# Vision tower with a top-k expert layer: table rows written from the LN2 stage, and the experts' down products in plain fp32 with output dims on partitions

**Profiler page.** One profiled execution on the slowest core, in us unless ns is written; L12 is line 12 of the kernel. 1 busy time (PEld: TensorE's weight loads), 2 busy tenths in 40 slices (PEclk: granted clock), 3 DMA queues, 4 the chain that ended last, 5 costly groups with the idle time before them and its releaser, 6 DMA issues. The chain is left out here.

```text
span 657.0 us, 12849 instructions
## 1 busy us (share of the span) xinstructions
PE 573.9 (87%) x4582; PEld 495.6 (75%) x4582; DVE 414.9 (63%) x816; ACT 329.6 (50%) x785; POOL 335.9 (51%) x197
## 2 busy tenths in 40 slices
PE   4999879999999999989009979999999999999980
PEld 4888546777777765768008977999999999999980
DVE  2345456777777774957003652888888888888840
ACT  4665234454544443662002323776766767776740
POOL 4666044442234712341001262588888888888744
PEclk9999979999999999999555998999999999999995
DMA  7449100000000000002120115466666777776221
GB/s 266 138 130 339 67 0 1 1 1 1 0 0 0 0 2 0 1 28 55 40 27 21 29 33 171 152 168 167 166 164 168 187 194 193 195 186 169 37 18 13
DMA packets 51938, 58.00 MB, mean 88 GB/s; under 512 B 35648, under 2 KB 44288, under 8 KB 49856
## 3 DMA queue, kind: packets, MB, share of 16 engines
q1 hardware_dynamic: 17600, 49.57, 22.8%
q0 software_dynamic: 34304, 7.99, 9.0%
HBM read 50.23 MB, written 7.06 MB: 87 GB/s over the span
## 5 line engine op out<-in xcount | busy, mean ns | idle before, releaser
L1497 POOL DMA_INDIRECT y_out<-f_y,f_ids_out x48 | 114.0, 2376 | 28.8 <-issue 16.0
L899 POOL DMA_INDIRECT got<-table,ids x48 | 88.8, 1850 | 33.0 <-issue 16.5
L344 POOL TENSOR_TENSOR b_kblk<-b_kT,s_headmask 96x1536 f32<-96x1536 f32 x15 | 41.7, 2781 | 86.5 <-ACT b_kT L517 86.5
L1310 PE MATMUL psum<-d_hi,f_hid_hi 128*87 128x192 f32 (+1 forms) x288 | 73.3, 254 | 0.0
L1310 PE MATMUL psum<-d_lo,f_hid_hi 128*87 128x192 f32 (+1 forms) x288 | 72.5, 252 | 0.0
L1310 PE MATMUL psum<-d_hi,f_hid_lo 128*87 128x192 f32 (+1 forms) x288 | 72.3, 251 | 0.0
L1284 PE MATMUL psum<-f_x_hi,gu_hi 128*128 128x260 f32 x192 | 64.3, 335 | 0.7 <-ACT f_gate L1376 0.7
L1434 DVE TENSOR_TENSOR gu_lo<-gu_raw,gu_hi 128x768 fp32r<-128x768 f32 x60 | 56.2, 956 | 6.2 <-ACT gu_hi L1340 5.6
L1340 ACT ACTIVATE gu_hi<-gu_raw 128x768 fp32r<-128x768 f32 x60 | 50.3, 838 | 17.4 <-PE psum L1310 17.4
L1455 DVE TENSOR_TENSOR f_hid<-f_gate,psum 128x260 f32<-128x260 f32 x96 | 40.6, 424 | 28.3 <-PE psum L1284 23.3
L1158 POOL TENSOR_TENSOR d_hid<-d_gate,d_up 128x416 f32<-128x416 f32 x15 | 16.7, 1115 | 80.1 <-ACT d_up L1056 80.1
(11 more groups left out here) (182 smaller groups left out, 1607.8 us busy)
## 6 DMA issues: line engine op xcount, KB each, us to landing
gu_raw<-expert_gu_in SPq DMA_DIRECT2D x16, 1536.0 KB, 8.5
d_raw<-expert_d_in SPq DMA_DIRECT2D x16, 576.0 KB, 6.7
a_raw<-patches_in SPq DMA_DIRECT2D x16, 512.0 KB, 4.1
y_out<-d_base SPq DMA_DIRECT2D x20, 78.0 KB
table<-rows SPq DMA_DIRECT2D x2, 522.0 KB
a_tok_w<-tok_w_in SPq DMA_DIRECT2D x1, 768.0 KB, 4.5
got<-table,ids POOLq DMA_INDIRECT x48, 7.4
y_out<-f_y,f_ids_out POOLq DMA_INDIRECT x48, 6.7
```

The costliest lines, as they stand in the source:

```text
L344: eng.tensor_tensor(kblk[par][:, m, :, 0:HH * PATCHES].rearrange("p b (h k) -> p b h k", h=HH), kT[:, m, :, 1:SEQ].unsqueeze(2).broadcast_ ...
L899: nc.gpsimd.indirect_dma_start(out=t["got"][p][0:n, b, :], out_offset=None, in_=table, in_offset=bass.IndirectOffsetOnAxis(ap=t["ids"][p][ ...
L1310: last = nc.tensor.matmul(down_b[b][0:n, :], xt[:, f, slots], wt[:, f, :], start=(f == 0 and i == 0), stop=(f == FET - 1 and i == 2), skip ...
L1497: nc.gpsimd.indirect_dma_start(out=out, out_offset=bass.IndirectOffsetOnAxis(ap=ids_out[p][0:n, b:b + 1], axis=0), in_=y[p][0:n, b, :], in ...
```

**Old kernel.**

- median of 3 runs: 658.6 us
- profiled execution: its own time / its span: 658.82 us / 657.0 us
- PE, DVE, ACT, POOL busy, share of the span: 87%, 63%, 50%, 51%
- LN2 stage: about 254 to 287 us of the span
- middle stage: about 287 to 403 us
- granted PE clock at 290 to 310, 310 to 330, 330 to 350, 350 to 370 us: 1.00, 0.59, 0.50, 0.80
- PE busy in the same four stretches, of 20 us each: 20.00, 1.67, 4.28, 20.00 us
- 455 to 630 us: busy sum of PE, POOL in every 25 us: 23.9 to 24.7, and 21.7 to 22.3 up to 605 us
- 455 to 630 us: PE waits for DVE `hot`, 8 times: 2.6 us in all

**Reference program.**

```python
h = h + ffn(layernorm(h))                       # LN2
def ffn(x):                                     # n = 2080, E = 16, F_EXP = 768
    scores = sigmoid(x @ gate_weight.T)
    topk_score, topk_ids = top_k(scores.T, 260) # tokens of each expert
    xg = x[topk_ids]
    gate = silu(einsum('ecd,efd->ecf', xg, Wg))
    up = einsum('ecd,efd->ecf', xg, Wu)
    out = einsum('ecf,edf->ecd', gate * up, Wd) * topk_score[..., None]
    y = zeros((n, d)).at[topk_ids.reshape(-1)].add(out.reshape(-1, d))
    shared = silu(x @ Ws_g.T) * (x @ Ws_u.T) @ Ws_d.T
    return y + shared
```

**Patch.**

1. The LN2 stage writes rows 0 to 255 of the table's columns itself, chunk by chunk, in 24 DMAs of 87 or 86 rows of 1 KB; each row is complete in SBUF because ScalarE copies the last 64 dims a second time. Only the 16 scores of each token are written in the middle stage, in three DMAs of 64-byte pieces, and ScalarE issues them.
2. The down weights and the hidden tile are no longer split. The down product is plain fp32 with the weights stationary: six matmuls for output dims 0 to 127 and six for dims 128 to 191, the latter alternating between the lower and the upper 64 columns of the array, both with 260 slots streaming.
3. ScalarE copies the two results to SBUF. While the next expert's gate and up products run, after their third group, TensorE turns them to slot rows (a transpose of the main part and a product with a stacked identity `fold` that also sums the two tail halves), and ScalarE scales them after that expert's third gate. The last expert's are turned at the end, behind four filler matmuls.
4. The load of an expert's down weights now waits for the down product that used the buffer. Two small tiles of the slot search become fp16.

```diff
+        @block.sync
+        def _(sp):
+            for c in range(CHUNKS):
+                sp.wait_ge(s("row_ready"), c + 1)
+                for j in range(JT):
+                    n = TP if j < JT - 1 else LAST
+                    at = c * CT + j * TP
+                    sp.dma_start(table[at:at + n, 0:SCORE],
+                                 rows[0:n, j * CHUNKS + c, 0:SCORE]).then_inc(t["table_out"], 16)
...
-                nc.scalar.activation(rows[:, :, 0:D].rearrange("p (j g) d -> p j g d", j=JT)[:, :, c, :], row_b,
-                                     ACT.Identity).then_inc(s("row_ready"), 1)
+                tile = rows.rearrange("p (j g) d -> p j g d", j=JT)[:, :, c, :]
+                nc.scalar.activation(tile[:, :, 0:D], row_b, ACT.Identity)
+                nc.scalar.activation(tile[:, :, D:SCORE], row_b[:, :, MAIN:D], ACT.Identity).then_inc(s("row_ready"), 1)
...
-            at = table.rearrange("(g t) r -> t g r", t=CT)
-            for j in range(JT):
-                n = TP if j < JT - 1 else LAST
-                tile = slice(j * CHUNKS, (j + 1) * CHUNKS)
-                sp.dma_start(at[j * TP:j * TP + n, :, 0:D], rows[0:n, tile, 0:D]).then_inc(t["table_out"], 16)
-                sp.dma_start(at[j * TP:j * TP + n, :, D:SCORE], rows[0:n, tile, MAIN:D]).then_inc(t["table_out"], 16)
-            sp.wait_ge(s("score_rows"), 1)
-            for j in range(JT):
-                n = TP if j < JT - 1 else LAST
-                tile = slice(j * CHUNKS, (j + 1) * CHUNKS)
-                sp.dma_start(at[j * TP:j * TP + n, :, SCORE:ROW], rows[0:n, tile, D:]).then_inc(t["table_out"], 16)
...
-            nc.scalar.activation(rows[:, :, D:D + E], turn_b.rearrange("p (i e) -> p i e", e=E),
+            nc.scalar.activation(rows[:, :, SCORE:ROW], turn_b.rearrange("p (i e) -> p i e", e=E),
                                  ACT.Identity).then_inc(s("score_rows"), 1)
+            act.wait_ge(s("score_rows"), 1)
+            at = table.rearrange("(g t) r -> t g r", t=CT)
+            for j in range(JT):
+                n = TP if j < JT - 1 else LAST
+                nc.scalar.dma_start(at[j * TP:j * TP + n, :, SCORE:ROW],
+                                    rows[0:n, j * CHUNKS:(j + 1) * CHUNKS, SCORE:ROW]).then_inc(t["table_out"], 16)
...
-                        pool.wait_ge(t["table_out"], 16 * 3 * JT)
+                        pool.wait_ge(t["table_out"], 16 * JT * (CHUNKS + 1))
...
-        hid = [sb(f"hid{p}", [128, CAP]) for p in range(2)]
-        hid_hi = sb("hid_hi", [128, FET, CAP], FP32R)
-        hid_lo = sb("hid_lo", [128, FET, CAP], FP32R)
+        hid = sb("hid", [128, FET, CAP])
+        y_main = sb("y_main", [128, CAP])
+        y_tail = sb("y_tail", [128, CAP])
         y = [sb(f"y{p}", [SLOTP, 3, D]) for p in range(2)]
         gate_b, up_b = bank[0:2], bank[2:4]
         x_b = [b[:, 0:CAP] for b in bank[4:6]]
-        down_b = [bank[6][:, 0:D], bank[7][:, 0:D], bank[4][:, 0:D]]
+        main_b, tail_b = bank[6][:, 0:CAP], bank[7][:, 0:CAP]
+        y_b = [bank[6][:, 0:D], bank[6][:, 256:256 + D], bank[7][:, 0:D]]
...
-                sp.dma_start(raw[p][0], a["expert_gu"][e]).then_inc(s(f"gu_loaded{p}"), 16)
-                sp.wait_ge(s("d_split"), 2 * (e - 2)) if not least(e, 3) else None
-                sp.dma_start(raw[p][1], a["expert_d"][e]).then_inc(s(f"d_loaded{p}"), 16)
+                sp.dma_start(raw[p], a["expert_gu"][e]).then_inc(s(f"gu_loaded{p}"), 16)
+                sp.wait_ge(s("down_done"), 2 * (e - 1))
+                sp.dma_start(d_raw[p], a["expert_d"][e]).then_inc(s(f"d_loaded{p}"), 16)
...
-                            n_part += 1
-
-            def down(e, p, one):
+                        n_part += 1
+                        if n_part == TURN_BACK_AT and not least(e, 1):
+                            turn_back(e - 1)
+
+            def down(e, p):
+                if not least(e, 2):
+                    pe.wait_ge(s(f"d_loaded{p}"), loads_of(e, p) - 16)
                 if not least(e, 1):
-                    pe.wait_ge(s("d_split"), 2 * e)
-                wh, wl = hi[p][1], lo[p][1]
-
-                early, late = range(FET - 2), range(FET - 2, FET)
-                for b, fs in ((0, early), (1, early), (0, late), (1, late), (2, range(FET))):
+                    pe.wait_ge(s("y_ready"), 3 * e)
+                w = d_raw[p]
+                for f in range(FET):
+                    pe.wait_ge(s("hid_ready"), FET * e + f + 1)
+                    last = nc.tensor.matmul(main_b, w[:, f, 0:MAIN], hid[:, f, :], start=(f == 0), stop=(f == FET - 1),
+                                            skip_group_check=True)
+                last.then_inc(s("down_done"), 1)
+                for f in range(FET):
+                    half = f % 2
+                    last = nc.tensor.matmul(tail_b[half * TAIL:(half + 1) * TAIL, :], w[:, f, MAIN:D], hid[:, f, :],
+                                            start=(f < 2), stop=(f >= FET - 2), skip_group_check=True)
+                last.then_inc(s("down_done"), 1)
+
+            def turn_back(e):
+
+                pe.wait_ge(s("y_kept"), 2 * e + 2)
+                for b in range(3):
                     n = THIRDS[b]
                     slots = slice(b * SLOTP, b * SLOTP + n)
-
-                    if fs[0] == 0 and not one:
-                        pe.wait_ge(s("y_ready"), 3 * e - 2 + b)
-                    if b == 2 and one:
-                        pe.wait_ge(s("x_ready"), 2 * e + 4)
-                    for f in fs:
-                        if b == 0:
-                            pe.wait_ge(s("hid_split"), FET * e + f + 1)
-                        for i, (xt, wt) in enumerate(((hid_hi, wh), (hid_hi, wl), (hid_lo, wh))):
-                            last = nc.tensor.matmul(down_b[b][0:n, :], xt[:, f, slots], wt[:, f, :],
-                                                    start=(f == 0 and i == 0), stop=(f == FET - 1 and i == 2),
-                                                    skip_group_check=True)
-                    if fs[-1] == FET - 1:
-                        last.then_inc(s("down_done"), 1)
+                    nc.tensor.transpose(y_b[b][0:n, 0:MAIN], y_main[:, slots], ident)
+                    last = nc.tensor.matmul(y_b[b][0:n, MAIN:D], y_tail[:, slots], t["fold"], start=True, stop=True,
+                                            skip_group_check=True)
+                    last.then_inc(s("y_turned"), 1)
...
+            stay_awake(nc, t, bank[0], 4)
+            turn_back(E - 1)
...
-            def round_hidden(n, f):
-                act.wait_ge(s("hid_ready"), n + 1)
-                nc.scalar.activation(hid_hi[:, f, :], hid[f % 2][:, :], ACT.Identity).then_inc(s("hid_rounded"), 1)
...
+            def keep_y(e):
+
+                act.wait_ge(s("down_done"), 2 * e + 1)
+                if not least(e, 1):
+                    act.wait_ge(s("y_turned"), 3 * e)
+                nc.scalar.activation(y_main[:, :], main_b, ACT.Identity).then_inc(s("y_kept"), 1)
+                act.wait_ge(s("down_done"), 2 * e + 2)
+                nc.scalar.activation(y_tail[:, :], tail_b, ACT.Identity).then_inc(s("y_kept"), 1)
+
+            def scale_y(e, p):
+
+                if not least(e, 2):
+                    act.wait_ge(s(f"added{p}"), 24 * (e - p))
+                act.wait_ge(s("score_kept"), e + 1)
+                for b in range(3):
+                    if b != 1:
+                        act.wait_ge(s("y_turned"), 3 * e + b + 1 + (b == 0))
+                    n = THIRDS[b]
+                    nc.scalar.activation(y[p][0:n, b, :], y_b[b][0:n, :], ACT.Identity,
+                                         scale=score[p][0:n, b:b + 1]).then_inc(s("y_ready"), 1)
 
             def body(e, p, after):
                 for f in range(FET):
@@ -1374,30 +1395,17 @@
                     if not least(n, 2):
                         act.wait_ge(s("hid_ready"), n - 1)
                     nc.scalar.activation(gate[f % 2][:, :], gate_b[f % 2][:, 0:CAP], ACT.Silu).then_inc(s("gate_ready"), 1)
-                    if f > 0:
-                        if f == 1 and not least(e, 1):
-                            act.wait_ge(s("down_done"), 3 * e)
-                        round_hidden(n - 1, f - 1)
+                    if f == SCALE_AT and not least(e, 1):
+                        scale_y(e - 1, 1 - p)
                     if after and 0 < f < 4:
                         round_weights(e + 1, 1 - p, f)
-                round_hidden(e * FET + FET - 1, FET - 1)
                 if after:
                     round_rows(e + 1)
-                    for j in (4, 5):
-                        round_weights(e + 1, 1 - p, j)
                 if after == 3:
                     keep_slot_ids(e + 3, 1 - p)
-
-                if not least(e, 2):
-                    act.wait_ge(s(f"added{p}"), 24 * (e - p))
-                act.wait_ge(s("score_kept"), e + 1)
-                for b in range(3):
```

(84 more changed lines are left out.)

**Forecast.** Bounds: a standstill behind one store in the middle stage, and nearly full PE in the experts. 658.6 - 31 - 5 + 2 = 625 us with overlap, 643 without; named 628, range 612 to 645.

**Effect.** The kernel now needs 15.0% more time.

The changed kernel takes 755.5 us, median of 4 runs (751.1 to 760.5), against 656.6 us for the kernel before: 1.150 times as long, 95% interval 1.139 to 1.162. The profiled execution took 759.7 us, its span 757.9 us. The forecast was 628 us.

What follows compares the result with a forecast made beforehand.

Steps and rivals of the forecast that it cites:

- The middle stage: Middle stage: ScalarE's wait behind base stores queued on SyncE goes, -37 us; score writes add 6 us standstill; sum -31 us.
- Cost by pieces: Table writes: cost goes by pieces, now half as many, spread over the LN2 stage, so row writes end with it.
- The tail halves overlap: Expert down product: the tail takes 1.35 us if its halves overlap, 2.7 us if not; overlap held somewhat likelier.
- The product's own cost: Expert down product in plain fp32, turning back included: 4.8 us with overlap, 6.1 without, against 4.84 for the fp32r matmuls.
- One-hot tiles come earlier: Expert stage: earlier one-hot tiles give back about 0.35 us each.
- The late adds: Tail of the kernel: grows 2 us, as the last adds start later.
- The strongest way to be slower: Row writes fall behind, score writes hold ScalarE, tail halves run in sequence: about 674 us; chance of slower 0.03.

**Why the prediction was wrong.**

The main cause of the measured outcome is that the expert half of the change stretched the loop from one expert to the next from 14.7 us to 22.8 us on average, by waits, and by the lower clock after them, and not by work. It costs 114.5 us: with the new table writes and the old expert stage the kernel took 641.0 us, with both 755.5 us. Two things make up most of it, some 96 us; undoing both, as below, gave 659.3 us:

- The one-hot tile came late. The change put it on VectorE behind the split of the next-but-one expert's gate weights, which waits for ScalarE's rounding, which now stands behind ScalarE's copies of the down result. PE waited up to 3.7 us for it in 13 experts, 47.6 us in all, and then ran at the lower clock (five products in 1.29 us instead of 0.71). With the tile put first again, and nothing else changed, the kernel took 705.6 us: 50 us of the 114.5.
- The adds to the output land behind the weight loads, and everything waits for the adds. Rows are now scaled in the next expert, so the adds start later, and the third of an expert is often issued just before the loads are: 2.4 to 3.0 us before them it took 13.1 to 15.3 us to land, in seven of the first 12 experts, and 4.1 us or more before them 7.5 to 7.8 us, in the other five; in the kernel before the slowest took 8.0 us. The next adds wait for it, and so does ScalarE's copy of ids and scores, then the gates, the turning of the gathered rows, the down product and the next loads, so the collision comes again, here in about every other expert and in the kernel with the tile put first and the copy moved behind the fourth gate in nearly every one. That kernel still took 706.2 us (the best of four 690.2); with the weight loads left out of it, 646.8 us; with all loads kept and the adds started about 2 us earlier, 659.3 us. So it is the phase, not the amount of traffic, and it is worth 31 to 59 us there, by which of these times are compared. The copy moved alone, with the tile still late, gave 725.6 us.

Point by point:

- **The middle stage (forecast: -31 us).** Right in its mechanism: base stores queued behind table writes, and the 39.3 us wait is gone. The size was off: PE's first expert product came 16.8 us earlier, and the table half alone gained 14.5 us. Two terms were mis-sized. I let the row writes end with the LN2 stage, at no cost; they held SyncE for 32.35 us, and no engine began the next stage before SyncE had issued the last one, 10.7 us later than before. That they follow each other at 297.7 and 298.2 us is the evidence; no run varied it. And the score writes held ScalarE for 9.15 us, where I took 6. A small slip stands beside them: base copies every 4.0 us put the seventh at 323.7 us and not near 322.5, which takes 1 us off the gain. With all three the forecast becomes -31 + 10.7 + 3.2 + 1.2 = -16 us, near the 16.8 us measured. The sum also left out the clock, which stood at 0.50 from 298 to 320 us; what that cost, no run shows.
- **Cost by pieces.** I took a table write to cost by its number of pieces. 24 writes held SyncE for 1.35 us each, though with 87 pieces they should have taken an eighth of 5.6 us, 0.7 us. This rule was wrong by nearly a factor of two. (The 5.6 us were not right for each write before either: after one of 0.3 and one of 5.6 us the other four held SyncE for 6.1 to 10.7 us.) What stayed was the rate of bytes: 56 GB/s from 288 to 299.6 us before, with pieces of 768 and 256 bytes, and 57 GB/s from 288 to 298 us after, with pieces of 1 KB, so fewer and longer pieces gained little. The Trainium skill, "DMA: Bandwidth & Descriptors", section "Why a DMA increments its semaphore by 16 and not by 1", says that a transfer is spread over the largest number of engines up to 16 that divides its slowest dimension; for 87 rows that is 3, and for the 86 rows of every third write 2. The trace agrees with it: the 16 DMA engines were busy for 0.18 of the time from 288 to 298 us, with next to nothing else to do, and 3 of 16 is 0.19, 2 of 16 0.13.
- **The tail halves overlap (forecast: somewhat likelier than not).** Right: 1.46 us for the tail against 2.76 for the main part. The Trainium skill, "TensorEngine Tiling (Array Packing)", section "Key Properties", says that different tiles of the array can work in parallel; this row agrees. The 628 us named, between 625 with overlap and 643 without, lay nearer 625 than "somewhat likelier" gives, some 632; that decided nothing.
- **The product's own cost (forecast: 4.8 us with turning back).** Nearly right: 2.76 + 1.46 us, and the turning 0.77 us where the clock was full. The kernel without the waits and without the loads took 646.8 us, where the table half alone, with the old product, took 641.0 us; the kernel before took 3 us more beside the first (658.5) than beside the second (655.5). So plain fp32 gave nothing, and where no loads stand in its way it took 3 to 6 us.
- **One-hot tiles come earlier (forecast: -0.35 us an expert).** This step failed, in its sign. I counted the work that leaves VectorE and didn't read the new order in which it stands. The wait grew from some 0.3 us to up to 3.7 us an expert, and putting the tile first again took 50 us off.
- **The late adds (forecast: +2 us, at the very end).** This is the other step that failed. I took the deferral for a shift that costs once; it was worth 31 to 59 us. In the steady stretch of the kernel before, the adds were issued 3 to 8 us into the next expert and ScalarE's copy came within 1 us of the last landing, so there was little slack to use up; in the kernel with the tile first and the copy moved, the first expert's adds began 7.8 us into the next, 5 us later than before. That closed the loop, and brought the third add onto the next loads.
- **The strongest way to be slower (forecast: 674 us).** It was sought in the table writes and the tail halves. The row writes did fall behind and the score writes did hold ScalarE, but what that cost (10.7 and 9.15 us) left a gain, and the tail halves overlapped. The loss lay in the order of the waits between experts, which no term of the sum had.

**What to carry to other kernels.**

Before a step is deferred into the next iteration, follow what waits for its result, through buffers that are reused and transfers that must land, back to the step itself, and compare the length of that loop with the iteration; a copy that fitted with hardly anything to spare before will stall. Ask also which large transfers start when the deferred one now does. When work is taken off an engine, read the order of what remains: an instruction that waits on another engine delays all behind it, and a pause of TensorE is paid again in clock.

**What the runs showed of the hardware that I had not expected.**

- A small accumulating transfer issued 2.4 to 3.0 us before 2.1 MB of loads landed after 13.1 to 15.3 us instead of 7.5 to 7.8, in the changed kernel's first 12 experts, while the two adds ahead of it, issued 2.4 us and more earlier, weren't slowed (5.9 to 6.4 us). The Trainium skill, "DMA: Bandwidth & Descriptors", section "Queues, rings and completion order", says that each DMA engine takes turns between the queues at packet granularity. That would make the small pieces wait at each turn for pieces of a load; the late landings agree with it, but no run here shows the turns.
- Issuing DMAs of 87 or 86 pieces of 1 KB again and again held SyncE for 1.35 us each, and three of 64-byte pieces (688 or 696 pieces each) held ScalarE for 9.15 us, though that queue had been empty.
